# The last batch's tail in halves over freed PSUM banks, and centred rows for its gate

## What was changed

For the last batch alone the transposed probabilities of odd heads go to `bankK` (free by then) and those of even heads to `bankP`, so a transpose waits for the emptying of the head before the last one and not of the last. P times V of its heads 4 to 7 goes pair by pair into `bankS`; the context parts (`oT`) are split in two halves of columns, each with its high and low part, and the output projection in two halves too. Its gate's transposes take rows from which only the mean is subtracted (`gate_center` writes them into `y_o`), and the factor `rstd` is put on the logits when they are copied out (`last_logits`). The scaled rows `x2` are still written, for the gather. Orders of GpSimd, ScalarE, VectorE and TensorE in `finish` change; TensorE gets 20 `warm` products. Of the low parts of the first expert's weights, only the first half of W1 is still computed before the search; the second half and W2 follow after the first expert's token numbers and gates.

```diff
+        def p_bank(slot, k, h):
+            if not slot.steady and slot.s + k == B - 1 and h % 2:
+                return bankK
+            return bankP
...
@@ GpSimd, finish @@
                 output_rstd(a)
                 residual(a)
+                gate_rstd(b)
+                residual_and_bias(b)
                 output_rstd(b)
-                residual_and_bias(b)
-                gate_rstd(b)
+                residual_and_bias(c)
                 gate_rstd(c)
-                residual_and_bias(c)
                 output_rstd(c)
                 gate_rstd(d)
...
@@ ScalarE @@
+            def high_o_last(slot, part):
+                b, _, _ = slot.at(-1)
+                wait_for(act, pv_done, H * b + 4 * part + 4)
+                wait_for(act, wo_full, b)
+                cols = slice(2 * part, 2 * part + 2)
+                bank = bankS[:, 0, :] if part else bankO
+                nc.scalar.activation(oT[:, 0, cols, :], pieces(KI, S)(bank)[:, cols, :], ACT.Copy).then_inc(o_high, 1)
...
+            def last_logits(slot):
+                b, par, _ = slot.at(-2)
+                bank = t_bank_of("gate")
+                wait_for(act, g_rstd, b + 1)
+                wait_for(act, t_full[bank], t_number(slot, "gate"))
+                settle(act)
+                nc.scalar.activation(logits[:, bass.ds(b * E, E)], bankT[bank][0:S, 0:E], ACT.Copy,
+                                     scale=rstd_g[:, par:par + 1]).then_inc(t_free[bank], 1)
...
                 empty_p(c, -1, 6)
+                empty_p(c, -1, 7)
+                high_o_last(c, 0)
+                empty_t(b, "x2T", x2T[:, :, :], pieces(KD, S))
+                high_o_last(c, 1)
+                empty_logits(b)
                 first_high1(0)
-                empty_p(c, -1, 7)
-                high_o(c)
-                first_high1(1)
-                empty_t(b, "x2T", x2T[:, :, :], pieces(KD, S))
-                empty_logits(b)
-                first_high2(0)
                 empty_t(c, "x2T", x2T[:, :, :], pieces(KD, S))
                 empty_logits(c)
+                first_high1(1)
+                first_high2(0)
+                empty_t(d, "x2T", x2T[:, :, :], pieces(KD, S))
+                last_logits(d)
                 first_high2(1)
-                empty_t(d, "x2T", x2T[:, :, :], pieces(KD, S))
-                empty_logits(d)
...
@@ VectorE @@
+            def low_o_last(slot, part):
+                (the low part of the same half of columns)
+            def gate_center(slot):
+                b, par, _ = slot.at(-2)
+                wait_for(dve, g_mv, b + 1)
+                settle(dve)
+                nc.vector.tensor_scalar(y_o[:, :], x1[:, par, :], mv_g[:, par, 0:1], None, ALU.subtract).then_inc(xc_done, 1)
+            def low_w1_first(k):
+                wait_for(dve, w1_high, k + 1)
+                last = nc.vector.tensor_tensor(even1[:, 1, k, :], raw1[:, k * FF:(k + 1) * FF], even1[:, 0, k, :].bitcast(F32),
+                                               ALU.subtract)
+                if k == KD - 1:
+                    last.then_inc(w1_low, 1)
...
                 divide(c, -1, 3)
+                gate_stats(b)
                 out_stats(b)
                 out_rows(b)
-                gate_stats(b)
+                gate_norm(b)
                 gate_stats(c)
-                low_o(c)
-                gate_norm(b)
+                low_o_last(c, 0)
                 gate_norm(c)
+                low_o_last(c, 1)
                 out_stats(c)
                 out_rows(c)
                 gate_stats(d)
+                gate_center(d)
                 gate_norm(d)
-                low_w2_first()
-                low_w1_first()
+                low_w1_first(0)
...
             spread(0, 1)
             hot(0)
             ids(0, 0, 0)
             gates(0, 0)
+            low_w1_first(1)
+            low_w2_first()

             dve.wait_ge(first_sent, 1)
             spread(1, 2)
...
@@ TensorE @@
+                bank = p_bank(slot, k, h)
+                if not slot.steady and slot.s + k == B - 1 and h:
+                    wait_for(pe, k_free, 5 * B)
+                    wait_for(pe, p_free, n - 2)
+                else:
+                    wait_for(pe, p_free, n - 1)
...
+            def attend_last(slot, pair):
+                b, par, _ = slot.at(-1)
+                wait_for(pe, neg_done, H * (b + 1))
+                wait_for(pe, p_free, H * b + 2 * pair + 2)
+                attend_pair(bankS[:, 0, :], par, pair).then_inc(pv_done, 2)
+            def project_last(slot, part):
+                b, _, _ = slot.at(-1)
+                wait_for(pe, o_low, b + part + 1)
+                if part == 0:
+                    wait_for(pe, wo_free, b)
+                for c in (2 * part, 2 * part + 1):
+                    last = products(bankV[0:S, 0:D], lambda a: oT[:, a, c, :], lambda a: wo[:, a, c, :],
+                                    c == 0, c == KI - 1)
+                if part:
+                    last.then_inc(wo_full, 1)
...
                 transpose_p(c, -1, 6)
                 transpose_p(c, -1, 7)
-                attend(c, -1, 1)
-                project_out(c)
+                attend_last(c, 2)
+                attend_last(c, 3)
+                project_last(c, 0)
                 transpose_x2(b)
+                project_last(c, 1)
                 gate_logits(b)
                 transpose_x2(c)
+                warm(3)
                 gate_logits(c)
-                transpose_x2(d)
+                warm(14)
+                transpose_centered(d)
+                warm(3)
                 gate_logits(d)
```

More of the change, by code:

```diff
@@ L354, in flamingo_block_kernel @@
         t_high = sem("t_high")
+        xc_done = sem("xc_done")
         kv_high, q_high, wo_high = sem("kv_high"), sem("q_high"), sem("wo_high")
@@ L778, in empty_p @@
                 nc.scalar.activation(pT[0:KR, h, :, :],
-                                     bankP[0:KR, 0:KT * S].rearrange("p (t s) -> p t s", t=KT),
+                                     p_bank(slot, k, h)[0:KR, 0:KT * S].rearrange("p (t s) -> p t s", t=KT),
                                      ACT.Copy).then_inc(p_free, 1)
@@ L787, in high_o @@
                 nc.scalar.activation(oT[:, 0, :, :], pieces(KI, S)(bankO), ACT.Copy).then_inc(o_high, 1)
+            def high_o_last(slot, part):
[5 more added lines that the diff above has]
+                nc.scalar.activation(oT[:, 0, cols, :], pieces(KI, S)(bank)[:, cols, :], ACT.Copy).then_inc(o_high, 1)
             def first_high1(k):
                 wait_for(act, w1_in, 16)
-                last = nc.scalar.activation(even1[:, 0, k, :], raw1[:, k * FF:(k + 1) * FF], ACT.Copy)
-                if k == KD - 1:
-                    last.then_inc(w1_high, 1)
+                nc.scalar.activation(even1[:, 0, k, :], raw1[:, k * FF:(k + 1) * FF], ACT.Copy).then_inc(w1_high, 1)
             def first_high2(k):
@@ L1318, in low_o @@
                 nc.vector.tensor_tensor(oT[:, 1, :, :], pieces(KI, S)(bankO), oT[:, 0, :, :].bitcast(F32), ALU.subtract).then_inc(o_low, 1)
[L1320 to L1325, removed]
+            def low_o_last(slot, part):
+                b, _, _ = slot.at(-1)
+                wait_for(dve, o_high, b + part + 1)
+                wait_for(dve, wo_full, b)
+                cols = slice(2 * part, 2 * part + 2)
+                bank = bankS[:, 0, :] if part else bankO
+                nc.vector.tensor_tensor(oT[:, 1, cols, :], pieces(KI, S)(bank)[:, cols, :], oT[:, 0, cols, :].bitcast(F32),
+                                        ALU.subtract).then_inc(o_low, 1)
+            def gate_center(slot):
[9 more added lines that the diff above has]
+                    last.then_inc(w1_low, 1)
             def low_w2_first():
@@ L1665, in low_w1 @@
             def low_w1(e, par):
-                wait_for(dve, w1_high, e + 1)
+                wait_for(dve, w1_high, e + KD)
                 nc.vector.tensor_tensor(w1[par][:, 1, :, :].rearrange("p k n -> p (k n)"), raw1[:, :],
@@ L1876, in transpose_p, with attend_pair @@
                 wait_for(pe, scaled, n)
-                wait_for(pe, p_free, n - 1)
+                bank = p_bank(slot, k, h)
[4 more added lines that the diff above has]
+                    wait_for(pe, p_free, n - 1)
                 for t in range(KT):
-                    last = nc.tensor.transpose(bankP[0:KR, t * S:(t + 1) * S], prob[:, h % 4, t * KR:(t + 1) * KR],
+                    last = nc.tensor.transpose(bank[0:KR, t * S:(t + 1) * S], prob[:, h % 4, t * KR:(t + 1) * KR],
                                                ident[0:S, 0:S])
                 last.then_inc(p_full, 1)
+            def attend_pair(bank, par, pair):
+                for t in range(KT):
+                    for side, rows in enumerate(SIDES):
+                        h = 2 * pair + side
+                        last = nc.tensor.matmul(bank[rows, pair * S:(pair + 1) * S], V[0:KR, par, t, h * DH:(h + 1) * DH],
```

(18 more changed lines are left out.)

## What the kernel has to compute

```python
# attention, per batch (b = 16, 112 latents, 375 + 112 keys, 8 heads of 64)
attn = jax.nn.softmax(sim, axis=-1)
out = jnp.einsum('bhij,bhjd->bhid', attn, v)
out = out.transpose(0, 2, 1, 3).reshape(b, m, INNER)
return layer_norm(out @ Wo, ln_o_w, ln_o_b)
...
x = x + jnp.tanh(g_xattn[0]) * _L0_xattn_ref(ctx_1024, _layernorm(x), ...)
x = x + jnp.tanh(g_ffn[0]) * _L0_ffn_ref(_layernorm(x), ...)
...
# feed-forward layer: every expert takes its k = 448 best tokens of all 1792
S = jax.nn.sigmoid(xt @ Wg).T
G, I = jax.lax.top_k(S, k)
ex = xt[I]
hid = gelu(jnp.einsum('ekh,ehf->ekf', ex, W1) + b1[:, None, :])
out = (jnp.einsum('ekf,efh->ekh', hid, W2) + b2[:, None, :]) * G[..., None]
```

## Where the time went without the edit

| what | before |
|---|---|
| time, median of 3 runs | 735.4 us (735.32 to 735.56) |
| profiled execution: its own time, span | 735.01 us, span 733.2 us |
| TensorE (PE) busy | 668.1 us, 91% of the span |
| VectorE (DVE) busy | 578.3 us, 79% |
| ScalarE (ACT) busy | 492.1 us, 67% |
| GpSimd (POOL) busy | 345.7 us, 47% |
| PE share of 488 to 493 us | 0.45 of 5.00 us, granted clock 0.50 |

### Profiler output for the unedited kernel

How to read it: one execution, slowest core, us unless ns; L and a number is a source line. 1 busy time by engine, 2 the same in 40 slices (tenths; PEclk the granted TensorE clock), 3 DMA queues, 4 the chain that set the end, 5 groups by cost and what they waited for, 6 DMA issues and landing times.

```text
span 733.2 us, 16445 instructions
## 1 busy us (share of the span) xinstructions
PE 668.1 (91%) x5015; PEld 559.3 (76%) x5015; DVE 578.3 (79%) x1577; ACT 492.1 (67%) x1004; POOL 345.7 (47%) x382
## 2 busy tenths in 40 slices
PE   6899999999999999999999999831599999999992
PEld 6667877877877878778778777720489999999992
DVE  7878888888888888888888877468678898888851
ACT  2679888988989989989889899830033454243520
POOL 1644564554654654645646544330043446644433
PEclk8999999999999999999999999965599999999996
DMA  7310050110110101101100000041014446654422
GB/s 209 104 35 1 29 162 14 36 43 16 33 31 27 33 20 39 33 19 33 40 13 6 19 13 8 14 152 46 0 51 140 91 105 162 158 148 105 86 26 25
DMA packets 29863, 42.61 MB, mean 58 GB/s; under 512 B 3472, under 2 KB 23760, under 8 KB 29712
## 3 DMA queue, kind: packets, MB, share of 16 engines
q1 hardware_dynamic: 24192, 34.78, 15.6%
q0 software_dynamic: 5632, 7.34, 6.3%
HBM read 34.78 MB, written 7.34 MB: 57 GB/s over the span
## 4 chain that ended last, share of the span: by engine, by line
PE 84%; DVE 7%; issue 3%; POOL 1%; DMA 1%; ACT 1%; SPq 0%; DVEq 0%; POOLq 0%; ACTq 0%
PE bankK L407 22%; PE bankV L407 21%; PE bankS L407 10%; PE bankO L1895 7%; PE bankP L1879 7%; PE bankS L1869 7%; PE bankT L1845 4%; DVE hit L1596 2%; PE bankT L1800 2%; PE bankT L1854 1%; DMA lat_w<-in_L_xattn_ln_l_b_dram 1%; PE bankO L2138 1%; DVE cand L1604 1%; PE bankT L1927 1%; PE bankP L2148 0%
## 5 line engine op out<-in xcount | busy, mean ns | idle before, releaser
L520 POOL TENSOR_TENSOR rnorm<-ss_max,minus_half 122x8 f32<-122x8 f32 (+1 forms) x80 | 134.9, 1686 | 6.7
L1094 ACT ACTIVATE hid<-bankS,b1T 128x448 f32<-128x448 f32 x64 | 40.7, 636 | 96.7 <-PE bankS L407 95.1
L407 PE MATMUL bankV<-even 128*122 128x512 f32 x384 | 105.2, 410 | 0.0
L407 PE MATMUL bankK<-even 128*122 128x512 f32 x366 | 99.5, 407 | 1.1 <-DVE even L1292 0.7
L1225 DVE CUSTOM_DVE_ANT_0 prob<-bankS,nm 112x488 f32<-112x488 f32 x128 | 82.4, 662 | 18.1 <-PE bankS L1869 15.6
L628 POOL DMA_INDIRECT ex<-tokens_scratch,idx x32 | 42.6, 1332 | 107.5 <-issue 81.0
L764 ACT ACTIVATE prob<-prob,least 112x488 f32<-112x488 f32 x128 | 90.2, 707 | 1.1 <-DVE least L1225 0.9
L518 POOL TENSOR_SCALAR ss_max<-ss 122x8 f32<-122x8 f32 (+1 forms) x80 | 27.8, 347 | 133.8 <-DVE ss L1190 133.7
L771 ACT ACTIVATE prob<-prob,rden 112x488 f32<-112x488 f32 x128 | 84.1, 705 | 0.0
L407 PEld LDWEIGHTS bankK<-even 128*122 128x122 f32 x366 | 63.5, 184 | 22.5 <-issue 6.2
L778 ACT ACTIVATE pT<-bankP 122x448 f32<-122x448 f32 x128 | 69.4, 542 | 15.4 <-PE bankP L1879 13.3
(11 more groups left out here) (229 smaller groups left out, 1451.8 us busy)
## 6 DMA issues: line engine op xcount, KB each, us to landing
raw<-in_L_ffn_W_dram SPq DMA_DIRECT2D x16, 1024.0 KB, 5.8
ctx_in<-in_ctx_dram SPq DMA_DIRECT2D x16, 375.0 KB
x_in<-in_x_dram SPq DMA_DIRECT2D x16, 112.0 KB
x_res<-in_x_dram SPq DMA_DIRECT2D x16, 112.0 KB, 2.1
out_dram<-x SPq DMA_DIRECT2D x16, 112.0 KB, 1.9
tokens_scratch<-x SPq DMA_DIRECT2D x16, 112.0 KB, 1.9
raw<-in_L_xattn_Wkv_dram SPq DMA_DIRECT2D x2, 512.0 KB, 8.6
b_all<-in_L_ffn_b_dram SPq DMA_DIRECT2D x1, 896.0 KB, 5.3
```

What stands on the lines that cost most here:

```text
L407: mm = nc.tensor.matmul(out, lhs(a), rhs(b), start=first and n == 0, stop=last and n == 2)
L520: nc.gpsimd.tensor_tensor(rnorm[0:rows, m, :], ss_max[0:rows, m, :], minus_half[0:rows, 0:H], ALU.pow).then_inc(rn_done, 1)
```

## On the chip

Run time stayed within half a per cent, up by 0.48%.

After the change the kernel takes 738.7 us (median of 8 runs, 736.98 to 740.91), beside 735.53 us for the kernel before on the same chip (8 runs, 734.13 to 736.53). The ratio of the two is put at 1.0048, with a 95% interval of 1.0032 to 1.0063: some 3.5 us slower by the ratio, 3.2 us by the medians. The profiled execution, the fastest of the eight, took 736.98 us with a span of 735.2 us, 2.0 us over the span before.

A forecast was written before the change was run, and what follows sets the result against it. One chain, from the last batch's context through `tied` and the search to the first gather, was taken to set the end. Gains 2.0 + 0.7 + 0.1 - 0.6 = 2.2 us gave 733.2 us, 8 in 10 between 731.9 and 734.9.

The forecast's parts named there:

- the moved low parts take 3.4 us where VectorE idled 1.96 us; the rest ends before the gather does: Around the first expert's gather: low parts moved there take 3.4 us, 1.96 us of it in VectorE's idle time.
- I take off 0.6 us: At the first gather: the second expert's two 1 MB loads, starting at 531 and 533 us beside it, cost 0.6 us.
- 2.0 + 0.7, and 0.1: Gains in the sum: 2.0 us from low parts before `tied`, 0.7 from earlier transposes, 0.1 without a stated source.
- The freed low parts: Before `tied`: only half of one low part, about 1.14 us, stays ahead on VectorE, which frees 2.0 us.
- the centred rows: Last batch's gate: rows need only the mean, so transposes can start about 1 us earlier; 0.7 us counted.
- 0.3 us together: Before the last logits: weight copies and 14 warm products leave 0.7 us of the transposes' about 1 us earlier start.
- bring little: Last batch's projection in two halves: little gain, ending within 0.3 us of 480.12 us.
- The way to slower that I named: Loads ahead of gather's packets hold it some 4.5 us, half-clock warm products eat the earlier start: 737.5 us; slower: 0.10.

## Looking back

### Why the prediction was wrong

The forecast was 2.2 us faster; the kernel became 3.5 us slower. The main cause: the low parts of the first expert's weights, moved from ahead of the search to beside the first expert's gather, delay that gather, on which the chain waits, by holding up its issue and by releasing two loads beside it. In the profiled execution the first expert's token numbers came 3.56 us earlier, but the stretch from them to the second expert's transposes grew by 5.74 us. With the low parts moved behind the issue of the gathers (so that the loads follow later too) and all else as after the change, the kernel took 735.14 us, 0.9988 of the kernel before (0.9966 to 1.0010), where the change had stood at 1.0048 (1.0032 to 1.0063). That takes the loss away, but does not bring the gain that was forecast; the rest lies in the warm products ahead of the last gates, below.

- **The step that failed: "the moved low parts take 3.4 us where VectorE idled 1.96 us; the rest ends before the gather does".** They were priced as VectorE time alone. While they run, GpSimd does not get on with the first gather's issue: 4.06 us instead of 1.31, ending 1.19 us behind the last low part. With the loads issued but the low parts done before the search it took 1.31 us, and with the loads held back but the low parts in place 4.05, so VectorE's work does it. The last issue started 2.59 us later, counted from the token numbers. The Trainium skill's page "SBUF — State Buffer", section "Who interferes with whom", says that a VectorE instruction with two SBUF inputs contends with a GpSimd instruction that reads SBUF. The low parts have two SBUF inputs, and the trace agrees in that the issue ends only behind them; that the issue waits to read its token numbers is not shown by any run.
- **The second expert's two loads beside the gather, "I take off 0.6 us": right in kind, too small.** The last landing took 4.34 us against 2.66, so 1.68 us. With the loads held until the rows were transposed it took 2.67, and the kernel stood at 1.0027 of before (1.0009 to 1.0045) instead of 1.0048; those intervals overlap, so the size is read from the traces.
- **Not in the sum: TensorE's clock.** The later gather left TensorE idle for 4.39 us; its granted clock fell to 0.50, and the first expert's transposes and products took 1.47 us more (0.49 + 0.98) in the profiled execution. This follows from the late gather. Keeping TensorE busy with many more warm products did keep the clock up, but held the transposes back as long, 738.97 us in all; so the clock's part alone is read from the trace and not shown by a run.
- **`tied` earlier by 2.8 us (2.0 + 0.7, and 0.1 for which the sum gives no source): about 1.8 came** when counted from the last softmax sums in the two profiled executions. The freed low parts and the centred rows worked, but for ScalarE's weight copies and the 14 warm products (products whose result nobody reads, put ahead of the last batch's transposes to keep TensorE's clock up) I had allowed 0.3 us together. The copies cost nothing (ScalarE ended them at 484.15 us and then waited 1.35 us for the transposes); the warm products hold the transposes back by 1.54 us at full clock, and by 3.82 us in a trace where the clock was half for most of them and they took 5.03 us. Without the warm products ahead of the last gates, and with the low parts behind the gathers' issue, the kernel took 731.96 us, 0.9959 of before (0.9941 to 0.9977). That the warm products cost time is shown in the traces (6.39 us from the last output statistics to `tied` without them, against 7.24 and 9.52 with them); the ratios (0.9959 and 0.9988) point the same way, with intervals that overlap a little.
- **The last batch's projection in two halves would "bring little": right.** From the last softmax sums to the last output statistics it took 9.07 us, against 9.01 before.
- **A gain I did not see:** `tied` and the score conversions behind it took 2.41 us up to the first step of the search instead of 3.72. In the trace they now end before GpSimd's work on the sigmoids begins (489.60), where they ran beside it (from 489.11, `tied` at 489.30).
- **The way to slower that I named** (both loads ahead of the gather's packets, which hold it some 4.5 us, and warm products at half clock; 737.5 us) held parts of what happened: the last landing took 4.34 us, and the half clock ahead of the search shows in other traces, though not in that of the change. It did not hold the largest part, GpSimd's issue, so that its total comes near the 738.7 us measured is in part chance.

What stays open: the medians of these kernels lie up to 2.7 us above their profiled executions, and only part of that is explained by the granted clock ahead of the search. No run takes the halves or the centred rows alone, so their shares are read from the traces.

### What to carry to other kernels

Work moved off the chain into an engine's idle time is not free if another engine's issue runs there: look at what GpSimd issues in that window, and at which loads the moved work releases (here the issue cost 2.59 us and the loads 1.68). Put such work behind the issue, with a signal from the issuing engine: the first issue then took 1.31 us and not 4.06. Warm products stand in order with the work they are meant to speed up, so compare what they hold back (1.54 to 3.82 us here) with what the clock saves behind them (0.28 us on the transposes, 0.39 on the gate and 0.13 on the transpose of `tied`).

### What the runs showed of the hardware

- An indirect DMA's issue on GpSimd took 4.06 us when two float32 subtractions of VectorE (1.22 and 2.28 us, both inputs in SBUF) ran without a gap, and 1.31 us without them. The same shows further on in both kernels: an issue that began inside a 2.16 us bf16 product of VectorE with both inputs in SBUF (`carry_e`) took 2.19 us and ended 1.18 us behind it (issue from 542.52 us before the change, 544.03 after). Beside VectorE operations of 0.49 to 1.08 us issues took 1.01 to 1.43 us.
- Two 1 MB loads from SyncE's queue beside GpSimd's gathers stretched the last landing from 2.66 to 4.34 us, and to 5.80 when they went out within 1.4 us of the token numbers.
- VectorE's operations take longer beside GpSimd as well: the same operation on the scores (L1580 before, L1624 after) took 0.70 us beside GpSimd's work on the sigmoids and 0.28 us ahead of it; with all low parts ahead of the search it ran beside that work again and took 0.70.
- After the change TensorE had no work from 533.70 to 538.09 us; its granted clock fell from 1.00 to 0.50 near 537.5 and was back at 1.00 from 545 on, under products without a gap. With the loads held TensorE stood idle for 2.69 us ahead of the transposes, and the clock was 0.50 from 538 to about 545; with the low parts behind the issue it stood idle for 1.44 and 1.19 us there, and the clock stayed at 1.00. The Trainium skill's page "TensorE: Matmul & The Clock Gate" (Part 1) says that the throttled state is the default and activity releases it; the traces agree: after the change the clock was 0.50 while TensorE was nearly idle in the search (0.41 us of work in 500 to 505 us), and 1.00 from 531 us, during the warm products from 524.94 to 533.70.
